# A decoder's alignment stage: row flags moved to GpSimd and TensorE, the block edge read from PSUM, distances and paths moved in blocks, both sweeps in one program block

## What was changed

In the forward sweep, diag_le_up and not_left are worked out on VectorE for one row in each slot; the product (diagonal) goes to GpSimd in chunks of eight rows, and the thresholds become a sum of three TensorE matmuls with scaled identities, brought from PSUM by ScalarE. The shift matmul writes two copies of the edge into PSUM: the scan takes its first value from one of them directly, and ScalarE stores the other into R (or I), which the following row's q (or X) reads. The value BIG of the first block comes from an additional row 32 of R. In the backward sweep the path takes four VectorE operations per four rows, one after each scan. Distances of the first eight blocks and path rows of the first four go by transfers of their own between the row layout and the skewed one, without the scratch tensor; the distances are worked out in two column pieces (128 and 384). The initial zeros of D come from GpSimd. Both sweeps are in one program block.

Below, "..." stands for lines left out: unchanged ones, small initialisations, and removed ones that stand in the listing above.

```diff
--- before.py
+++ after.py
@@ -55,9 +55,9 @@
...
-        big[b * BLK + BLK - 1] = BIG
         init0[b * BLK + BLK - 1] = 0
         last[b * BLK] = 0
...
+    to_first = np.zeros((1, 32))
+    to_first[0, [BLK - 1, 2 * BLK - 1]] = 1
+    put("shift_r", np.tile(np.concatenate([r, to_first]), 2))
+    put("shift_l", np.tile(l, 2))
...
@@ -504,186 +504,317 @@
         def sb(name, shape, dt=F32):
             return g.sb("dtw_" + name, shape, dt, stack=st)
-
-
+        NEAR, FAR = 8, 4
+        HALVES = (slice(0, P), slice(P, S))
+        DW, PW = S - NEAR * W, S - FAR * W
         rows = T + 2 * PAD
-        scr_d = [nc.dram_tensor(f"scratch_dist{b}", (rows, S), F32, kind="Internal").ap() for b in range(B)]
-        scr_p = [nc.dram_tensor(f"scratch_path{b}", (rows, S), F32, kind="Internal").ap() for b in range(B)]
+        scr_d = [nc.dram_tensor(f"scratch_dist{b}", (rows, DW), F32, kind="Internal").ap() for b in range(B)]
+        scr_p = [nc.dram_tensor(f"scratch_path{b}", (rows, PW), F32, kind="Internal").ap() for b in range(B)]
...
-        zero = sb("zero", [PAD, S])
+        zero = sb("zero", [PAD, DW])
         D = sb("D", [32, SLOTS, W])
-        R = sb("R", [32, SLOTS + 1, W + 1])
+        R = sb("R", [33, SLOTS + 1, W + 1])
         q = sb("q", [32, SLOTS, W])
-
-        isq, isn, nu = (sb(n, [32, SLOTS, W], BF16) for n in ("diag_le_up", "not_left", "up_less_1"))
+        isq, isn, th = (sb(n, [32, SLOTS, W], BF16) for n in ("diag_le_up", "not_left", "theta"))
         dg = sb("diag", [32, SLOTS, W + 1], BF16)
-        theta = sb("theta", [32, SLOTS, W], BF16)
         I = sb("I", [32, SLOTS + 1, W + 1], BF16)
         X = sb("X", [32, SLOTS, W], BF16)
-        t1, t2, t3 = isq, isn, nu
+        z, y = isq, isn
         path = sb("path", [32, SLOTS, W])
-        shl = sb("shift_l", [32, 32], BF16)
+        shl = sb("shift_l", [32, 64], BF16)
+        by_right, by_left, by_diag = (sb(n, [32, 32], BF16) for n in ("by_right", "by_left", "by_diag"))
+        two = sb("two", [32, 1])
         pn = sb("path_rows", [T, B, S])
...
+        s = g.sem_set("dtw", "nsq ctx2 dd d2 zero stored D0 D1 D2 D3 D4 D5 q R edge Redge init isn dg dgs dge "
+                             "ths th ok last zy m P pn0 pn1")
+        LAST = 101
+        CHUNKS = [(lo, lo + 8) for lo in range(0, 96, 8)] + [(96, LAST), (LAST, SLOTS)]
+        NCH = len(CHUNKS)
+        TH = [(max(lo - LAG, 0), hi - LAG) for lo, hi in CHUNKS[:-1]] + [(LAST - LAG, SLOTS)]
+        MASKED = sum(1 for lo, hi in TH[:-1] if hi > T)
+        PATHS = [(103, SLOTS)] + [(lo, lo + 4) for lo in range(99, 2, -4)] + [(0, 3)]
+        psE, psD, psG, psT = g.ps[0:3], g.ps[3:5], g.ps[5], g.ps[6:8]
+
+        def edge_psum(t, copy):
+            return psE[t % 3][32 * copy:32 * copy + 32, t:t + 1]
+
+        def dist_psum(b, n):
+            return (psE[b], psD[b])[n][0:T, HALVES[n]]
+
+        def theta_psum(c):
+            lo, hi = TH[c]
+            return psT[c % 2][0:32, 0:(hi - lo) * W].rearrange("p (t w) -> p t w", w=W)
+
+        def block_rows(t, k, b):
+            p = b * BLK + BLK - 1 - k
+            return t[p:p + 1, LAG * k:LAG * k + T]
+
+        def skewed(scr, width, n, lo, hi):
+            return bass.AP(tensor=scr.tensor, offset=scr.offset + W * (n - 1) + width * lo,
+                           ap=[[LAG * width - W, n], [width, hi - lo], [1, W]])
+
+        def path_done(slot):
+            return sum(1 for lo, hi in PATHS if hi > slot)
+
+        def row_ok(lo, hi):
+            return g.C("row_ok")[0:32, lo - T:hi - T].unsqueeze(2).broadcast_to([32, hi - lo, W])
         with nc.Block() as block:
+            @block.gpsimd
+            def _(pool):
+                def diagonal(c):
+                    lo, hi = CHUNKS[c]
+                    pool.wait_ge(s.isn, c + 1)
+                    nc.gpsimd.tensor_tensor(dg[:, lo:hi, 0:W], isq[:, lo:hi], isn[:, lo:hi], ALU.mult
+                                            ).then_inc(s.dg, 1)
+
+                def real_rows(c):
+                    lo, hi = max(TH[c][0], T), TH[c][1]
+                    pool.wait_ge(s.th, c + 1)
+                    nc.gpsimd.tensor_tensor(th[:, lo:hi], th[:, lo:hi], row_ok(lo, hi), ALU.mult).then_inc(s.ok, 1)
+
+                nc.gpsimd.memset(zero[:], 0.0)
+                nc.gpsimd.memset(D[:], 0.0).then_inc(s.zero, 1)
+                for c in range(NCH - 1):
+                    diagonal(c)
+                    if c and TH[c - 1][1] > T:
+                        real_rows(c - 1)
+                real_rows(NCH - 2)
+
             @block.scalar
             def _(act):
                 def diag_edge(c):
-                    lo, hi = span(c)
+                    lo, hi = CHUNKS[c]
                     lo = max(lo, LAG)
                     act.wait_ge(s.dgs, c + 1)
-                    nc.scalar.activation(dg[:, lo - LAG:hi - LAG, W], psG[c % 2][0:32, lo:hi], ACT.Identity
+                    nc.scalar.activation(dg[:, lo - LAG:hi - LAG, W], psG[0:32, lo:hi], ACT.Identity
                                          ).then_inc(s.dge, 1)
-                for b in range(B):
-                    nc.scalar.activation(nsq[:, b], g.nT[:, b], ACT.Square).then_inc(s.nsq, 1)
+                def theta(c):
+                    lo, hi = TH[c]
+                    act.wait_ge(s.ths, c + 1)
+                    nc.scalar.activation(th[:, lo:hi], theta_psum(c), ACT.Identity, bias=two[:]).then_inc(s.th, 1)
+
+                for c in HALVES:
+                    nc.scalar.activation(nsq[:, :, c], g.nT[:, :, c], ACT.Square).then_inc(s.nsq, 1)
                 nc.scalar.preload_act_table(ACT.Sqrt)
...
+                for n, c in enumerate(HALVES):
+                    act.wait_ge(s.d2, (n + 1) * B)
+                    nc.scalar.activation(dist[:, :, c], d2[:, :, c], ACT.Sqrt).then_inc(s.nsq, 1)
+                act.wait_ge(s.nsq, 4)
+                for b in range(B):
+                    act.dma_start(scr_d[b][PAD:PAD + T, :], dist[:, b, NEAR * W:]).then_inc(s.stored, 16)
+                act.wait_ge(s.zero, 1)
+                for k in (4, 5):
+                    for b in range(B):
+                        act.dma_start(block_rows(D, k, b), dist[:, b, k * W:(k + 1) * W]).then_inc(s.D3, 16)
+                act.wait_ge(s.init, 1)
                 for t in range(SLOTS - LAG):
-                    if t >= CH and t % CH == 2:
-                        diag_edge(t // CH - 1)
+                    for c in range(NCH - 2):
+                        if t == CHUNKS[c][1] + 5:
+                            diag_edge(c)
+                        if t == CHUNKS[c][1] + 8:
+                            theta(c)
                     act.wait_ge(s.edge, t + 1)
...
+                    nc.scalar.activation(R[0:32, t + LAG + 1, 0:1], edge_psum(t, 1), ACT.Identity
+                                         ).then_inc(s.Redge, 1)
+                for c in range(NCH - 2):
+                    if CHUNKS[c][1] + 5 >= SLOTS - LAG:
+                        diag_edge(c)
+                    if CHUNKS[c][1] + 8 >= SLOTS - LAG:
+                        theta(c)
+                diag_edge(NCH - 2)
+                diag_edge(NCH - 1)
+                theta(NCH - 2)
+                for k, t in enumerate(range(SLOTS - 1, LAG - 1, -1)):
+                    act.wait_ge(s.edge, SLOTS - LAG + k + 1)
+                    nc.scalar.activation(I[:, t - LAG, W:W + 1], edge_psum(t, 1), ACT.Identity
+                                         ).then_inc(s.Redge, 1)
             @block.tensor
             def _(pe):
                 def diag_shift(c):
-                    lo, hi = span(c)
+                    lo, hi = CHUNKS[c]
                     pe.wait_ge(s.dg, c + 1)
+                    if c:
+                        pe.wait_ge(s.dge, c)
+                    nc.tensor.matmul(psG[0:32, lo:hi], shl[:, 0:32], dg[:, lo:hi, 0], start=True, stop=True
+                                     ).then_inc(s.dgs, 1)
+
+                def theta_sum(c):
+                    lo, hi = TH[c]
+                    pe.wait_ge(s.dge, c + 1)
                     if c >= 2:
...
+                        pe.wait_ge(s.th, c - 1)
+                    nc.tensor.matmul(theta_psum(c), by_right[:], dg[:, lo:hi, 1:], start=True, stop=False)
+                    nc.tensor.matmul(theta_psum(c), by_left[:], isn[:, lo:hi], start=False, stop=False)
+                    nc.tensor.matmul(theta_psum(c), by_diag[:], dg[:, lo:hi, 0:W], start=False, stop=True
+                                     ).then_inc(s.ths, 1)
                 pe.wait_ge(s.ctx2, 1)
...
+                for n, c in enumerate(HALVES):
+                    for b in range(B):
+                        nc.tensor.matmul(dist_psum(b, n), ctx2[:, b * T:(b + 1) * T], g.nT[:, b, c], start=True, stop=False)
+                        pe.wait_ge(s.nsq, n + 1)
+                        nc.tensor.matmul(dist_psum(b, n), g.C("one")[:, 0:T], nsq[:, b, c], start=False, stop=True
```

(196 more changed lines are left out.)

124 lines of the change are left out of this document (4 added, 120 removed).

## The program it belongs to

```python
x = x + _L0_xattn_ref(ctx_1024, _layernorm(x, axis=-1))      # ctx: (2, 77, 128), x: (2, 512, 128)

def _align_one(small, large):                                # 77 rows, 512 rows
    D = _pairwise_euclidean(small, large)                    # sqrt(max(aa + bb - 2 ab, 0))
    R = _dtw_cost(D)              # R[i,j] = D[i,j] + min(R[i-1,j], R[i,j-1], R[i-1,j-1])
    i_idx, j_idx, valid = _backtrack(R, T_small, T_large)    # argmin over diagonal, up, left
    contrib = small[i_idx] * valid[:, None]
    return jnp.zeros((T_large, d)).at[j_idx].add(contrib)    # 0/1 path matrix times small
```

## The kernel as it stood

| | before |
|---|---|
| timed runs, median of 3 | 836.47 us (833.18 to 838.24) |
| profiled execution, span | 830.3 us |
| busy over the span: PE, DVE, ACT, POOL | 629.1, 620.8, 460.1, 81.3 us |
| granted TensorE clock, mean over the span | 0.859 |
| granted TensorE clock, 390 to 420 us | 0.50 (9.05 us PE busy, 27.81 us DVE busy of 30) |
| granted TensorE clock, 420 to 520 us | 0.58 |

### One profiled run, no edit

The page is one execution under the profiler, slowest core; times in us unless marked ns, Lnnn a source line. Parts: engine busy times, 40 slices in busy tenths (PEclk is TensorE's granted clock), DMA queues, the critical chain, the costliest instruction groups (busy, mean ns, idle before and its releaser), DMA issues. The chain is left out here.

```text
span 830.3 us, 9974 instructions
## 1 busy us (share of the span) xinstructions
PE 629.1 (76%) x2711; PEld 381.9 (46%) x2711; DVE 620.8 (75%) x1660; ACT 460.1 (55%) x1084; POOL 81.3 (10%) x68
## 2 busy tenths in 40 slices
PE   4798899899889863443332735899999999999666
PEld 2365555556555522332111311556666666666332
DVE  1687788778778436999997186598889888888257
ACT  3578777787877543443222210556655565565365
POOL 0000000000000000000000000133333333332000
PEclk9799999999999875555555566999999999999899
DMA  5001101001010003000000000000000000001000
GB/s 205 0 2 38 39 0 38 4 34 38 0 39 1 0 12 38 1 1 1 2 11 11 16 1 0 0 1 1 0 0 0 0 0 0 0 2 45 2 2 25
DMA packets 12553, 12.64 MB, mean 15 GB/s; under 512 B 7475, under 2 KB 10701, under 8 KB 12393
## 3 DMA queue, kind: packets, MB, share of 16 engines
q1 hardware_dynamic: 12329, 11.70, 5.0%
q10 hardware_dynamic: 192, 0.58, 0.2%
HBM read 10.23 MB, written 1.98 MB: 15 GB/s over the span
## 5 line engine op out<-in xcount | busy, mean ns | idle before, releaser
L1095 ACT ACTIVATE at_prob<-banks,at_bias 128x512 f32<-128x512 f32 x128 | 86.8, 683 | 92.9 <-DVE at_bias L1180 92.9
L1052 PEld LDWEIGHTS banks<-at_pT,at_vd 128*32 128x32 f32 x1024 | 109.2, 110 | 24.8 <-issue 23.5
L1037 PE MATMUL banks<-at_kc,at_QT 128*128 128x512 f32 x256 | 118.4, 605 | 1.5 <-DVE at_V L1203 1.5
L1052 PE MATMUL banks<-at_pT,at_vd 128*32 128x128 f32 x1024 | 117.8, 273 | 1.0 <-DVE at_pT L1184 1.0
L1139 POOL TENSOR_TENSOR at_kc<-at_kc,at_kl 128x512 f32<-128x512 f32 x32 | 40.5, 1267 | 632.5 <-DVE at_kc L1168 632.5
L1184 DVE STREAM_TRANSPOSE at_pT<-at_prob 128x1024 f32<-128x1024 f32 x64 | 79.3, 1240 | 14.0 <-ACT at_prob L1095 14.0
L1176 DVE TENSOR_REDUCE at_mx<-banks 128x2 f32<-128x1024 f32 x64 | 78.2, 1221 | 4.9 <-PE banks L1037 2.8
L1037 PEld LDWEIGHTS banks<-at_kc,at_QT 128*128 128x128 f32 x256 | 46.0, 189 | 53.7 <-issue 47.9
L334 PE MATMUL banks<-l_x,l_params 128*128 128x512 f32 x128 | 60.6, 618 | 2.8 <-DVE l_x L484 2.8
L341 PE MATMUL banks<-l_h,l_params 128*128 128x256 f32 x256 | 58.9, 383 | 0.0
L593 PE MATMUL banks<-dtw_R,consts 32*32 32x1 f32 x210 | 27.5, 198 | 36.6 <-DVE dtw_R L670 36.4
(11 more groups left out here) (240 smaller groups left out, 1167.4 us busy)
## 6 DMA issues: line engine op xcount, KB each, us to landing
l_params<-in_l SPq DMA_DIRECT2D x8, 774.5 KB, 4.4
params<-in_params SPq DMA_DIRECT2D x1, 1473.5 KB, 11.6
consts<-in_consts ACTq DMA_DIRECT2D x1, 550.0 KB, 4.7
x_rows<-in_x SPq DMA_DIRECT2D x1, 512.0 KB, 5.6
out<-out_rows SPq DMA_DIRECT2D x2, 256.0 KB, 2.5
scratch_heads<-at_oh SPq DMA_DIRECT2D x8, 56.0 KB
at_oT<-scratch_heads SPq DMA_DIRECT2D x1, 448.0 KB
dtw_D<-scratch_dist SPq DMA_DIRECT2D x2, 174.0 KB, 5.2
```

Source lines behind the costliest of these rows:

```text
L1037: nc.tensor.matmul(psS[p][:, c], QT[:, k % B, q0:q0 + P], kc[:, k % BODY], start=True, stop=True).then_inc(s.S, 1)
L1052: m = nc.tensor.matmul(psO[k % 2][0:G4 * DH, 0:P], vd[:, k % 2, r], pT[:, k % 2, :, r * Q32:(r + 1) * Q32], start=(r == 0), stop=(r == NR ...
L1095: nc.scalar.activation(prob[:, p, c], psS[p][:, c], ACT.Exp, bias=bias[:, p, c:c + 1], scale=float(SCALE), accum_out=sums[:, bass.ds(col, ...
```

## On the chip

The kernel now needs 1.7% more time.

The changed kernel takes 848.28 us (median of 4 runs, 847.1 to 850.2) against 835.62 us before: a ratio of 1.0167, interval 1.0129 to 1.0204. It is 12.7 us slower; 817 was forecast, so the sign was wrong. The profiled executions have spans of 845.9 us (change) and 830.3 us (before), 15.6 us apart.

The account below looks back on a forecast made before the run. The stage was taken as bounded by VectorE's two serial sweeps and transfers before and after; 2.7 + 7 + 1.1 + 6.4 + 2.5 = 19.7 us off takes 836.5 to 817 us, 803 to 832 in 8 of 10 cases.

Parts of the forecast that it names:

- the sign: Whole kernel: forecast to get faster, 836.5 to 817 us; chance of faster by over 1% 0.82, slower by over 1% 0.06.
- The step that failed: Slots of both sweeps: forward 0.61 to 0.53 or 0.54 us, backward 0.59 to 0.53, remaining operations nearly hidden in waits.
- The rival: Scans: first value from PSUM costs 0.12 us in each of 214, GpSimd slows VectorE; 843 us; slower by over 1% 0.06.
- Start: From the normalisation's end to the first q: first blocks go straight to their place, slots begin earlier; 2.7 us less.
- Forward sweep: Forward slots: 8 us less from shorter slots, 1 us given back for edges delayed by threshold matmuls; net 7 us less.
- off the path: Work newly given to GpSimd and ScalarE: claimed to add nothing to the kernel's time.
- Turn between the sweeps: Between forward and backward sweeps: 3.7 us becomes a chain over four engines of 2.6 us; 1.1 us less.
- Backward sweep: Backward slots: 0.59 to 0.53 us each, with no flag operation between X and the scan; 6.4 us less.
- End: After the backward sweep: most of 10 us done early, eight issues in series and one landing remain; 2.5 us less.

## Looking back

### Why the prediction was wrong

**Main cause.** The change put, ahead of VectorE's q (or X) and ahead of its scan, a wait for another engine's semaphore in front of the wait for VectorE's own. In that order each of the two dependent operations starts 0.05 to 0.08 us later: a backward slot took 0.65 us where 0.52 was to be had. With only the order swapped in the changed kernel it took 824.2 us instead of 848.28, faster than the kernel before by 1.2%. Some 210 slots times 0.13 us is 27 us; the alignment stage got 25.8 us shorter (173.10 to 147.31), the kernel 24. Why the order of two waits costs time inside the engine's queue stays open.

**The step that failed** is the one that put a forward slot at 0.53 to 0.54 us and a backward slot at 0.53. The operations of a bare slot were counted right. The waits, of which the diff adds one ahead of q and X and reorders those ahead of the scan, have no term in the sum at all: they were put at nothing without a reason. The runs showed 0.13 us a slot in that place. The Trainium skill (Perfetto Trace Analysis, Identifying Dependency Chains) says that an instruction that waits on several engines may get separate wait instructions ahead of it. That fits a gap without a busy row, but both orders have two waits, so it doesn't say why the order matters, and no run shows how the queue handles them.

**The rival had the right size by luck.** The prediction's way to the slow side was 0.12 us for each scan that takes its first value from PSUM, with GpSimd's work slowing VectorE's, 843 us in all. The first half is wrong: with the scans reading SBUF and the order of waits kept, the kernel took 845.7 us, a slot still 0.66 us; reading PSUM lengthens the scan by 0.01 us. The second half is real but the smaller part, as the forward sweep below shows.

**Term by term, with the waits put right** (changed kernel with only their order swapped, against the kernel before):
- Start, 2.7 us forecast: 1.3. ScalarE issued four small transfers in 3.58 us, and the q of slot 3 waited for its first edge copy behind them. With this start the piece varied between 13.05 and 14.86 us in five executions, so the term is known only to about 1 us.
- Forward sweep, 7 us forecast: 2.2. In the changed kernel GpSimd's product held VectorE up: an operation of 0.17 us took 0.65 beside one of 0.66 on GpSimd, 0.39 us lost in each of 12 slots, 4.7 us in all, and with the product on VectorE its forward sweep fell from 74.99 to 72.01 us. The sum had this work "off the path" and named it only in the rival. The Trainium skill (SBUF — State Buffer, SBUF: two separate sides) says that a VectorE operation with two SBUF inputs and a GpSimd operation that reads SBUF exclude each other for a whole instruction; the trace agrees (363.24 to 363.89 against 363.19 to 363.85). With the waits put right the same 12 slots lose 0.40 us each, 4.8 in all, but for two reasons. In ten of them the scan waits 0.22 to 0.28 us for an edge matmul that stands behind the threshold matmuls, together about 2.7 us, where the prediction gave back 1 us for all such delays. GpSimd's product accounts for about 2.1 us: the scan beside it takes 0.40 to 0.68 us instead of 0.28. So moving the product to VectorE as well took only 1.3 us off the forward sweep (61.54 to 60.24).
- Turn between the sweeps, 1.1 us forecast: 0.8.
- Backward sweep, 6.4 us forecast: 6.5. With no operation between X and scan and the waits in order, the term was right.
- End, 2.5 us forecast: 0.2. The prediction counted eight issues in series and one landing but gave an issue no price; the eight took 6.47 us together, 0.8 each, and the last landing sets the end.

So the sum of 19.7 us would have been 11.0 in the stage even without the main cause; the whole kernel gained 9.4 us (824.2 against 833.6). Outside the stage the two profiles of before and change differ by small amounts: 0.9 us ahead of it and 1.2 us after it in favour of the change, and near the end of the program 2.9 us against it, with nearly the same work at a lower granted clock. With the stage's own 14.8 us that makes the 15.6 us between the two spans. The stretches, before and after (bounds and length, busy times of PE, PEld, DVE, ACT and POOL with their instructions, granted clock, DMA share, GB/s):

```profile
770.00:800.00 30.00, 19.00 (x72) 10.26 (x71) 11.16 (x24) 12.42 (x31) 0.00 (x0) 0.89 0.01 2
```

```profile
782.70:812.70 30.00, 20.89 (x69) 10.94 (x67) 10.01 (x20) 11.84 (x30) 0.00 (x0) 0.78 0.01 2
```

Why the granted clock was 0.78 there instead of 0.89 was not tried, and stays open.

### What to carry to other kernels

In a chain of short dependent operations on VectorE, put the wait for the engine's own last result first and waits for other engines, usually long met, behind it; here that was worth 24 us of 848 at no other change. No run tried it on another engine. Look for this where start-to-start gaps grow and no row fills them, and compare with the first slots of a loop, which have fewer waits. Before handing small work to GpSimd beside a busy VectorE, count its whole duration as a possible stall of VectorE's two-input operations. Before placing matmuls of another job between the links of a chain, look at what the next link waits for: once the slots were short, the threshold matmuls held the edge back. Count small transfers by what an issue of the same shape takes.

### What the runs showed of the hardware that was not expected

- The order of two waits, one for VectorE's own producer, which is the last to finish, and one for another engine's, long met, changes the start of a VectorE operation by 0.05 to 0.08 us: X to scan 0.19 against 0.27, scan to X 0.33 against 0.38 (medians of the changed kernel in either order). With an operation on 128 elements between q and scan nothing is seen (0.31 both ways). Putting the costly order ahead of the scans of the kernel before left its time at 835.82 against 834.8 us, no measurable difference.
- A first value in PSUM is nearly free for a scan of 32 fp32 columns: 0.28 against 0.27 us.
- Single-input conversions on VectorE took 2.3 to 2.5 us beside GpSimd's initial memset of D, where the kernel before, without that memset, converted 32x32 elements in 0.16 us. The row is that of a 32x64 conversion, which ended with GpSimd's 3.04 us memset (305.41 to 308.45). No run moved the memset, so that it held them back is read from their common end:

```profile
305.96 2.53 DVE L751 CAST dtw_shift_l<-consts 32x64 bf16<-32x64 f32 x1
```
